# An attention and FFN layer on one core: the bf16 split of the row maxima moved from VectorE to GpSimd

## What was changed

`split_max` goes from DVE's program to POOL's. On DVE it stood at the end of the group's own step; on POOL it stands at the head of the next step, ahead of `rope_add`, and waits for the last maximum of the group (`p1_free`) and, ahead of that, for the transfer of the maxima of the group before (`max_in`). Its operations are linked by a semaphore of their own, `max_part`. `negM` gets a second slot, so that DVE can write the maxima of the next group while POOL reads.

```diff
-            negM = sb("negM", [P, GH, QT], F32)
+            negM = sb("negM", [P, 2, GH, QT], F32)
...
+                    def split_max(g):
+                        m = negM[:, g[1] % 2]
+                        hold(pool, max_in, g[0] * 16 + 16, passed)
+                        hold(pool, p1_free, g[0] * NU + NU + 3, passed)
+                        pool.tensor_copy(mp[:, 0], m).then_inc(max_part, 1)
+                        pool.wait_ge(max_part, g[0] * 3 + 1)
+                        pool.tensor_tensor(negR[:], m, mp[:, 0], ALU.subtract).then_inc(max_part, 1)
+                        hold(pool, max_part, g[0] * 3 + 2, passed)
+                        pool.tensor_copy(mp[:, 1], negR[:]).then_inc(max_part, 1)
+                        pool.wait_ge(max_part, g[0] * 3 + 3)
+                        pool.tensor_tensor(mp[:, 2], negR[:], mp[:, 1], ALU.subtract).then_inc(max_split, 1)
...
                             r = ROPES.get(ps, 0) + b * N_ROPE
+                            if sec.behind(st, 1):
+                                split_max(sec.behind(st, 1))
                             if mine:
                                 rope_add(r, sec.use("project", ps)[0])
...
-                        dve.tensor_reduce(negM[:, h:h + m, t],
+                        dve.tensor_reduce(negM[:, g[1] % 2, h:h + m, t],
...
-                    def split_max(g):
-                        dve.wait_ge(p1_free, g[0] * NU + NU + 3)
-                        a = link(dve.tensor_copy(mp[:, 0], negM[:]))
-                        dve.wait_ge(chain, a)
-                        a = link(dve.tensor_tensor(negR[:], negM[:], mp[:, 0], ALU.subtract))
-                        dve.wait_ge(chain, a)
-                        a = link(dve.tensor_copy(mp[:, 1], negR[:]))
-                        dve.wait_ge(chain, a)
-                        dve.tensor_tensor(mp[:, 2], negR[:], mp[:, 1], ALU.subtract).then_inc(max_split, 1)
...
-                            if g:
-                                split_max(g)
```

More of the change, by code:

```diff
@@ L184, in layer @@
         max_split = sem("max_split")
+        max_part = sem("max_part")
         max_in = sem("max_in")
@@ L858, in first_tile @@
                         dve.tensor_tensor(parts[:, 2], rp[:, 1], parts[:, 1], ALU.subtract).then_inc(lo_out, 1)
-                    CH_SECTION = 3 * NKV + 2 * QT + 1
-                    CH_FIRST = 2 * KT + 3 * NKV
+                    CH_SECTION = 2 * QT + 1
+                    CH_FIRST = 2 * KT
                     def section(sec):
```

## The program it belongs to

```python
# x: (4, 512, 512) fp32; 32 query heads, 8 key/value heads, head size 16; FFN width 1792
q = rope(x @ Wq.T); k = rope(x @ Wk.T); v = x @ Wv.T       # k and v shared by 4 query heads
logits = where(causal, q @ k.T * 0.25, lowest)
x = layernorm(x + (softmax(logits) @ v) @ Wo.T)
W1, W2, W3 = [mean_w + mean(abs(w - mean_w)) * sign(w - mean_w) for each pair]
x = layernorm(x + (silu(x @ W1.T) * (x @ W3.T)) @ W2.T)
```

## Baseline

| | |
|---|---|
| median of 3 runs | 1023.61 us (1023.01 to 1025.62) |
| the profiled execution, its span from first to last instruction | 1024.3 us |
| attention half, first pass 1 to about | 40.5 to 515 us |
| PE busy | 929.6 us (91%) |
| DVE busy | 737.6 us (72%) |
| ACT busy | 360.0 us (35%) |
| POOL busy | 232.6 us (23%) |
| granted PE clock, mean | 0.961 of full speed |

### Profiler output for the unedited kernel

The page is one execution under the profiler, slowest core; times in us unless marked ns, Lnnn a source line. Parts: engine busy times, 40 slices in busy tenths (PEclk is TensorE's granted clock), DMA queues, the critical chain, the costliest instruction groups (busy, mean ns, idle before and its releaser), DMA issues.

```text
span 1024.3 us, 17258 instructions
## 1 busy us (share of the span) xinstructions
PE 929.6 (91%) x5698; PEld 644.1 (63%) x5698; DVE 737.6 (72%) x1351; ACT 360.0 (35%) x681; POOL 232.6 (23%) x195
## 2 busy tenths in 40 slices
PE   4478989899798999999889899999999999999994
PEld 3234545455454554555457688888888888888883
DVE  7587766776667676776558577778777877778777
ACT  0035656655566556564753111111111111111124
POOL 2036233644227431220224101110111001110000
PEclk9598999999899999999899899999999999999997
DMA  5745676644346442231332101110011101110004
GB/s 176 126 119 161 198 189 207 172 138 133 110 160 161 148 113 76 86 80 45 105 109 88 43 1 62 62 62 30 32 61 61 61 0 61 61 61 1 1 0 165
DMA packets 49704, 95.44 MB, mean 93 GB/s; under 512 B 11424, under 2 KB 25760, under 8 KB 48608
## 3 DMA queue, kind: packets, MB, share of 16 engines
q1 hardware_dynamic: 49632, 94.53, 30.8%
HBM read 66.72 MB, written 14.02 MB: 79 GB/s over the span
## 4 chain that ended last, share of the span: by engine, by line
PE 71%; DVE 10%; issue 6%; DMA 5%; ACT 3%; SPq 2%; POOL 2%; ACTq 0%; DVEq 0%; POOLq 0%
PE PS L964 18%; PE PS L965 17%; PE PS L966 17%; PE PS L1079 5%; PE PS L1051 5%; PE PS L1069 4%; DVE negM L805 2%; PE PS L1071 2%; PE PS L1053 2%; DMA o_dram<-Oe 1%; DMA Qs<-parts 1%; SPq L350 1%; ACT Pt L596 1%; POOL rp L474 1%; DMA co<-wall 1%
## 5 line engine op out<-in xcount | busy, mean ns | idle before, releaser
L805 DVE TENSOR_REDUCE negM<-PS 128x1 f32<-128x384 f32 (+3 forms) x352 | 217.1, 636 | 114.6 <-PE PS L1053 112.3
L596 ACT ACTIVATE Pt<-PS 128x512 f32<-128x512 f32 (+1 forms) x352 | 194.4, 560 | 179.3 <-PE PS L1071 144.1
L1051 PE MATMUL PS<-Ks,Qs 96*128 96x384 bf16 (+3 forms) x512 | 144.0, 315 | 40.1 <-DVE negM L805 22.1
L964 PE MATMUL PS<-XH,WH 128*128 128x512 f32 x448 | 176.1, 393 | 3.8 <-DVE XL L761 3.8
L965 PE MATMUL PS<-XL,WH 128*128 128x512 f32 x448 | 175.4, 392 | 0.0
L966 PE MATMUL PS<-XH,WL 128*128 128x512 f32 x448 | 175.2, 391 | 0.0
L549 ACT ACTIVATE sg<-PS 128x512 f32<-128x512 f32 x56 | 33.6, 600 | 383.2 <-PE PS L966 383.2
L1069 PE MATMUL PS<-Qs,Ks 99*128 99x256 bf16 (+3 forms) x512 | 140.9, 308 | 12.2 <-ACT Pt L596 8.0
L711 DVE TENSOR_TENSOR y<-PS,y 128x512 f32<-128x512 f32 x224 | 138.6, 681 | 0.0
L1051 PEld LDWEIGHTS PS<-Ks,Qs 96*128 96x128 bf16 x512 | 51.1, 100 | 135.7 <-DVE negM L805 85.2
L470 POOL TENSOR_TENSOR Wr<-Wr 128x512 f32<-128x512 f32 x42 | 54.4, 1324 | 318.8 <-DMA Wr<-wall 318.8
(11 more groups left out here) (101 smaller groups left out, 1302.0 us busy)
## 6 DMA issues: line engine op xcount, KB each, us to landing
co<-wall SPq DMA_DIRECT2D x42, 512.0 KB, 5.0
Wr<-wall SPq DMA_DIRECT2D x42, 512.0 KB, 4.2
Qs<-parts SPq DMA_DIRECT2D x96, 128.0 KB, 3.7
o_dram<-Oe SPq DMA_DIRECT2D x32, 256.0 KB, 2.1
xraw<-xt SPq DMA_DIRECT2D x16, 256.0 KB, 3.9
Oc<-o_dram SPq DMA_DIRECT2D x16, 256.0 KB
y<-x SPq DMA_DIRECT2D x4, 1024.0 KB, 6.9
Inv<-inv_dram SPq DMA_DIRECT2D x16, 256.0 KB
```

The source lines that it names most:

```text
L596: act.activation(Pt[:, t % 2, h:h + m, P * t:S], PS[:, BANK_P2 + (g[1] * NU + n) % 2, 0:m * w].rearrange("p (m w) -> p m w", m=m), ACT.Exp ...
L805: dve.tensor_reduce(negM[:, h:h + m, t], PS[:, BANKS_P1[(g[1] * NU + n) % 3], 0:m * w].rearrange("p (m w) -> p m w", m=m), AX_X, ALU.max, ...
L964: pe.matmul(dst, stH, moH, start=(k == 0), stop=False)
L1051: pe.matmul(bank[:, i * w:(i + 1) * w], Qs[0:ROWS, GH * g[1] + h0 + i, P * t:P * (t + 1)], Ks[0:ROWS, g[1], 0:w], start=True, stop=False)
```

## A guess before measuring

PE, busy 929.6 of 1024.3 us, was taken as the bound, so only its standstills could yield time. Gains boundary by boundary summed to 10.1 us, giving 1014.2, less 0.7 for the median: 1013.5 us, range 1006.5 to 1020.5.

## Measured

Faster: a run takes 0.59% less time than it did.

The changed kernel took 1019.22 us in the median of 20 runs (1012.93 at the fastest), against 1024.46 us for the kernel before, 20 runs of it by now. The ratio is 0.9941, with a 95% interval of 0.9924 to 0.9958: 6.0 us faster, 4.3 to 7.8. One execution of the changed kernel (1083.3 us) and two of the kernel before (1190.7 and 1522.9 us) were far slower than the others and are left out of the ratio. The profiled execution of the changed kernel took 1019.75 us, with a span of 1018.0, 6.3 us less than the earlier trace rows.

What follows compares the result with a forecast made beforehand.

Steps and rivals of the forecast that it cites:

- forecast case: Whole kernel: the boundary gains come as summed, giving 1009 to 1017 us; chance 0.50.
- the rival of the transfer chain: Transfers and waits on POOL take more of the gain; some 5 us left, 1017 to 1020.5 us; chance 0.20.
- POOL's operations, 0.2 us each and 1.2 in all: The split on POOL: four operations of 0.2 us plus four handovers of about 0.1, 1.2 us per group.
- The new waits on POOL of about 1 us behind groups 2, 10 and 18: PE's transposition of the maxima would wait about 1 us for POOL's split, which runs after `split_x`.
- Batch 0, 4.5 us: Gains behind groups 0 and 1 (1.6 us), 2 (1.2), 3 (1.4) and at group 6 (0.3).
- Batch 1, 0.8 + 1.9 us: Gains of 0.8 us behind groups 9 and 10, between 0.3 and 1.3, and 1.9 us behind group 11.
- the cap of 0.3: Batch 2, behind groups 17 and 18: the transfer chain to ACT starts only 0.27 us earlier, limiting the gain to 0.3.
- Batch 2, 0.3 + 1.7 us: Gains of 0.3 us behind groups 17 and 18, limited by the transfer chain, and 1.7 us behind group 19.
- Batch 3, 0.9 us: Behind groups 25 and 26, with no `split_x`: standstills of 0.63 and 0.25 us go, 0.9 gained.
- Where the time would come back: PE's waits for the transfer of the maxima would rise from 4.2 us to about 6 to 8.
- The slower rival, a long split: POOL's split takes 5.1 us: about 1048 us; a loss from a split over 2.9 us; chance 0.08.
- DVE's small operations held by `split_x`: Behind six groups, DVE's split was held until POOL's `split_x` ended; casts of x should be no longer after the change.

Runs made afterwards that it cites:

- second profile: The changed kernel run and profiled once more, unaltered; ratio to the kernel before 0.9936 (0.9909 to 0.9963), 12 runs.
- the second buffer: The changed kernel with a second buffer for the rope's parts, used by the rope tile of step 2; ratio to the kernel before 0.9987 (0.9957 to 1.0017).
- the later high part: The changed kernel with ACT's rope high part in step 3 behind unit 6 instead of unit 3; ratio to the kernel before 0.9995 (0.9974 to 1.0017).

## Afterwards

### Why the prediction was right, and where its size was off

The direction and the range held; the time of 1019.2 us lies in 1006.5 to 1020.5, but outside the forecast case's own 1009 to 1017, and in the rival of the transfer chain (1017 to 1020.5, chance 0.20). The gain was 6.0 us where the sum said 10.1. The mechanism held in its main step: PE's waits for maxima went where they were expected to go (22.1 to 6.6 us, forecast about 9), new waits on POOL came behind `split_x`, and part was eaten by the chain of transfers. How much was eaten, and where, was not right. That the time still fell into the range owes something to the range's width.

The miss of 5.7 us between 1013.5 and 1019.2 can be laid out from the two profiles. Standstill fell by 8.0 us and not by 10.1: 2.1 us. Pass 1 began 1.45 us later: 1.5 us. PE was busy 0.2 us longer. And the sum took the median 0.7 us below the profiled span, as it was for the kernel before, while the median of the changed kernel lies 1.2 us above its profiled span: 1.9 us.

- *POOL's operations, 0.2 us each and 1.2 in all*: right, 0.198 and 0.218 us and mostly 1.15 to 1.16 in all. The handovers between two operations on POOL are 0.08 and 0.17 us. The Trainium skill (GPSIMD Engine Reference, "Engine selection") has GpSimd some 2 times slower with two inputs, and with one input roughly at line rate; the prediction had put the factor of 2 on all four operations, two of which are casts with one input. At 16 elements a row the subtraction takes 0.218 against 0.175 us, 1.25 times, and the cast 0.198 against 0.175. The row of 0.20 us was the better guide than the rule.
- *The new waits on POOL of about 1 us behind groups 2, 10 and 18*: right, 0.84, 0.92 and 0.92 us. Behind 11 and 19, where I had none and 0.15, they were 1.20 and 0.87 (0.58 and 0.58 in the second profile). Behind 3, where I had 0.5, there was none. In all 4.7 us against some 3.6 (4.3 in the second profile).
- *Batch 0, 4.5 us*: standstill fell by 5.9, and 1.4 of it was paid back at the start of group 8 (4.54 us against 3.11). That this leaves 4.5 is in part luck: I had let only group 6 pay there.
- *Batch 1, 0.8 + 1.9 us*: this is the term that failed. The wait at group 8 apart, PE's standstill fell by 1.1 us and not by 2.7, and the time between the starts of groups 8 and 16 not at all. Behind 9 and 10, 3.3 us of standstill went and 3.3 came, 0.92 for POOL and 2.40 for ACT. I read ACT's wait for POOL there (0.73 us, rows 8) as a sign that the transfer was out of the way. In the kernel before it was issued at 191.41 and landed 5.4 us later, 1.1 us ahead of POOL's release; a wait row names the last releaser alone, and this one was hidden. In the changed kernel it was issued only 1.8 us earlier, at 189.62, since it stands in SP's queue behind `Oc<-o_dram` (188.16), which waits for the landing of `o_dram<-Oe` (188.01), and it took 5.75 us. ACT went on 2.46 us earlier than before, no more than the 2.44 us that PE had been ahead since the start of group 8. So the cap of 0.3, and not 0.8, was near. Behind 11, POOL's 1.20 us left 0.7 of the 1.9.
- *Batch 2, 0.3 + 1.7 us*: standstill fell by 2.1, as the sum had it, though by other terms: 1.1 behind 17 and 18 (ACT's wait rose to 2.83 us, but PE's 0.59 us for ACT and 0.74 us for the maxima went with the rest) and 1.0 behind 19. The time fell by 0.5 alone, since PE was busy 1.6 us longer at a granted clock of 0.97 in place of 0.98.
- *Batch 3, 0.9 us*: standstill fell by 0.3. The 1.9 us of time are luck: PE was busy 1.6 us less at a granted clock of 1.00 in place of 0.98.
- *Ahead of pass 1, nothing*: 1.45 us later. It is hardly chance: in the two profiled kernels with the split in its old place pass 1 began at 40.3 and 40.5 us, in the other twelve profiles, one of them with the split still on DVE, at 40.9 to 42.2. PE's wait there for a rope product on DVE was 2.2 and 2.4 us in the first two and 2.5 to 3.4 in the others. What these kernels share against the first two is the second slot of `negM` or of the parts; no run tells why that would matter.
- *Where the time would come back*: I said PE's wait for the maxima, 6 to 8 us. It was 4.5 (6.4 in the second profile), and the exponentials went from 8.0 to 13.3 us (14.0). The cause, the transfer of the rope's low part, was on my list; that it acts through ACT's queue, where the exponentials stand behind the wait, was not. The runs with the second buffer and with the later high part show that it is one chain: where one of these waits was taken out, the next took its place.
- *The slower rival, a long split*: tested by lengthening it. No gain is left at 2.6 us, close to the 2.9 of the text.
- *DVE's small operations held by `split_x`*: they are gone, and the casts of x are about as long as before (591 ns on average, 584 before).

What stays open is the granted clock. Its median over the runs was 0.959 for the changed kernel and 0.963 for the kernel before on the same chip. Among the 29 runs of the kernel before, the eight at 0.956 to 0.958 took 1026.3 to 1030.5 us and the twelve at 0.965 or more 1019.0 to 1023.3. By these numbers a difference of 0.004 is worth some 3 us (an estimate), and may be part of what is missing from 10.1. No run held the clock fixed, so this is argued and not shown. The two profiles close without it only over the four batches together; within batches 2 and 3 it moved 1.6 us each way.

### What to carry to other kernels

A wait that disappears from one engine is worth what the chain behind it allows: before summing the standstills of PE, follow each queue for the next two steps and ask how far ahead of the last releaser of every wait the one before it came, since the profile names only the last. Moving short dependent operations from a loaded engine to an idle one paid most where the idle engine was free at that moment; behind its own long operations they came back as waits of 0.8 to 1.2 us. When two profiles are compared stretch by stretch, take standstill and busy time apart: the busy time moves with the granted clock. And an engine's wait for a transfer may be what keeps the DMA queues short for a small transfer that matters more.

### What the runs showed of the hardware that I had not expected

A transfer of 12 KB took 7.27 us to land when the three transfers of a rope tile's high part, a weight load and two loads of x were under way, with the engines busy for 85% of the stretch; at 70%, and without the weight load, it was there within 4.2 us. When it was put ahead of the rope's high part in step 7, PE went on 6.4 us after its issue in place of 5.5, and nothing measurable was gained; a load of y, 1 MB, was under way there in both (issued at 138.37 and 139.78).

On DVE, an operation of 16 elements that takes 0.16 to 0.18 us took up to 1.26 us when POOL ran a long operation on SBUF (1.19 and 1.24 us in the earlier trace rows, with POOL in the earlier trace rows). The Trainium skill (GPSIMD Engine Reference, "Specifications") says that the two share their SBUF interfaces, with contention when a DVE instruction has two SBUF inputs or runs in a 2-port mode; the trace agrees for the subtraction with two inputs (1.19 us). The cast, with one input, was held as long (1.24 us); in which mode it ran no row shows. On POOL the same small operations ran at their own length right behind its long ones, but three times, while DVE scaled y (an operation of 0.5 us), the cast and the subtraction took 0.34 and 0.40 us in place of 0.20 and 0.22.
